# First batch of an attention and feed-forward kernel: the turned input kept and put back, sums of a half in 128 columns, one weight piece moved

**Profiler page.** The page is one execution under the profiler, slowest core; times in us unless marked ns, Lnnn a source line. Parts: engine busy times, 40 slices in busy tenths (PEclk is TensorE's granted clock), DMA queues, the critical chain, the costliest instruction groups (busy, mean ns, idle before and its releaser), DMA issues.

```text
span 324.7 us, 7458 instructions
## 1 busy us (share of the span) xinstructions
PE 312.7 (96%) x2805; PEld 286.3 (88%) x2805; DVE 198.1 (61%) x400; ACT 190.9 (59%) x533; POOL 182.9 (56%) x226
## 2 busy tenths in 40 slices
PE   7899999999999799999999999999999999999995
PEld 3677888988989798997899998997899999999994
DVE  2768858866878476767767376767765232333322
ACT  2585998888885325658754315658665215666630
POOL 3478999685969513356549402455548414555640
PEclk9999999999999999999999999999999999999999
DMA  5827265465553201132222302132222202323002
GB/s 138 274 39 229 70 192 166 131 203 144 128 133 104 85 2 65 34 99 65 66 67 67 98 2 67 32 99 65 53 81 99 67 32 67 97 78 86 2 0 67
DMA packets 30706, 29.14 MB, mean 90 GB/s; under 512 B 13008, under 2 KB 19536, under 8 KB 30672
## 3 DMA queue, kind: packets, MB, share of 16 engines
q1 hardware_dynamic: 29584, 28.54, 31.1%
q10 hardware_dynamic: 1088, 0.13, 0.3%
HBM read 26.56 MB, written 2.10 MB: 88 GB/s over the span
## 4 chain that ended last, share of the span: by engine, by line
PE 69%; DVE 13%; ACT 11%; issue 3%; DMA 1%; POOL 1%; SPq 0%; DVEq 0%; POOLq 0%; ACTq 0%
PE f_ps L531 13%; PE f_ps L532 12%; PE f_ps L534 12%; ACT w_raw L885 6%; PE f_ps L555 4%; PE f_ps L556 4%; PE f_ps L557 4%; DVE e L718 2%; DVE max L701 2%; DVE e L713 2%; PE s_ps L555 2%; PE s_ps L556 2%; PE s_ps L557 2%; PE s_ps L487 2%; PE s_ps L499 2%
## 5 line engine op out<-in xcount | busy, mean ns | idle before, releaser
L531 PE MATMUL f_ps<-xn_hi,w_hi 128*128 128x256 f32 x448 | 128.5, 288 | 2.5 <-issue 1.6
L532 PE MATMUL f_ps<-xn_hi,w_lo 128*128 128x256 f32 x448 | 126.0, 282 | 0.0
L534 PE MATMUL f_ps<-xn_lo,w_hi 128*128 128x256 f32 x432 | 122.0, 282 | 0.0
L1014 POOL TENSOR_TENSOR w_lo<-w_raw,w_hi 128x512 fp32r<-128x512 f32 x78 | 100.1, 1289 | 35.9 <-DVE w_hi L758 35.4
L885 ACT ACTIVATE w_raw<-w_raw,scl 128x128 f32<-128x128 f32 x344 | 107.0, 390 | 1.3 <-DMA w_raw<-w_dram 1.3
L531 PEld LDWEIGHTS f_ps<-xn_hi,w_hi 128*128 128x128 f32 x448 | 84.8, 189 | 10.0 <-issue 9.2
L532 PEld LDWEIGHTS f_ps<-xn_hi,w_lo 128*128 128x128 f32 x448 | 84.3, 188 | 0.0
L534 PEld LDWEIGHTS f_ps<-xn_lo,w_hi 128*128 128x128 f32 x432 | 81.1, 188 | 0.0
L1046 POOL TENSOR_TENSOR h_lo<-h,h_hi 128x256 fp32r<-128x256 f32 x56 | 41.3, 737 | 68.1 <-ACT h_hi L922 65.8
L735 DVE SCALAR_TENSOR_TENSOR tg<-th,f_ps 128x256 f32<-128x256 f32 x56 | 23.4, 419 | 74.1 <-ACT th L913 74.0
L913 ACT ACTIVATE th<-f_ps 128x256 f32<-128x256 f32 x56 | 21.1, 377 | 52.8 <-PE f_ps L534 48.3
(11 more groups left out here) (137 smaller groups left out, 399.3 us busy)
## 6 DMA issues: line engine op xcount, KB each, us to landing
w_raw<-w_dram SPq DMA_DIRECT2D x87, 256.0 KB, 2.7
xs<-xr_dram SPq DMA_DIRECT2D x8, 256.0 KB, 4.2
out_dram<-xs SPq DMA_DIRECT2D x6, 256.0 KB, 2.2
kt<-kd_dram SPq DMA_DIRECT2D x28, 32.0 KB, 2.6
out_dram<-xs SPq DMA_DIRECT2D x4, 128.0 KB, 1.9
vp<-vd_dram SPq DMA_DIRECT2D x16, 16.0 KB, 2.6
e<-sel_dram SPq DMA_DIRECT2D x2, 64.0 KB, 2.8
e<-mask_dram SPq DMA_DIRECT2D x1, 128.0 KB, 3.9
```

Source lines behind the costliest of these rows:

```text
L531: pe.matmul(dst, w_hi[:, ring, kind, o, :], xn_hi[:, b % 2, o, :], start=(o == 0), stop=False)
L532: pe.matmul(dst, w_lo[:, ring, kind, o, :], xn_hi[:, b % 2, o, :], start=False, stop=False)
L534: last = pe.matmul(dst, w_hi[:, ring, kind, o, :], xn_lo[:, b % 2, o, :], start=False, stop=(o == OCTS - 1))
L1014: pool.tensor_tensor(w_lo[:, slot, kind, :, :], w_raw[:, kind, k % RAW, :, :], w_hi[:, slot, kind, :, :].bitcast(F32), ALU.subtract).then_ ...
```

**Starting point.**

| | before |
|---|---|
| time, median of 3 runs | 325.41 us (325.34 to 325.57) |
| the profiled execution's own time | 326.46 us |
| its span in the profile | 324.7 us |
| TensorE busy | 312.7 us (96%) |
| VectorE busy | 198.1 us (61%) |
| ScalarE busy | 190.9 us (59%) |
| GpSimd busy | 182.9 us (56%) |
| granted TensorE clock | 1.00 in every stretch looked at |

**Reference program.**

```python
# x (4, 256, 512), ctx (4, 64, 128): 32 heads of 16, 8 key/value heads, keys = values = ctx
xn = layernorm(x)
scores = einsum('bsgrd,btgd->bgrst', xn, ctx) / 4 + mask          # mask (256, 64)
x = x + einsum('bgrst,btgd->bsgrd', softmax(scores), ctx)
# feed-forward, 512 -> 1792 -> 512, weights stored as values and 128x128 block scales
xf = layernorm(x)
g, u = xf @ dequant(w1).T, xf @ dequant(w3).T
x = x + (silu(g) * u) @ dequant(w2).T
```

**Patch.**

- Keeping the input: after the first turn of batch 0, ScalarE copies each half's turned input from its bank into a part of `xs` that batch 2 will use later (`keep`); after the fourth exponent and piece 5 it writes them into the banks that take the sum (`bring_again`). `sum_turn_input` is gone, and TensorE accumulates the attention on what ScalarE wrote. The load of batch 2's input waits for that, and GpSimd's `half_add` no longer waits for `xs_read`.
- Sums: the four octets of a half are gathered in the same 128 columns, each octet with its own pattern of ones (`ones_q`, three more memsets), with twice as many matmuls of half the columns. VectorE's first transpose of a half reads 128 columns and not 512.
- Order on GpSimd: `early(6)` stands behind `root_of(2)` and `root_of(3)`, and `early(8)` behind `roots_of(1, 0)`.

```diff
+        def kept(j):
+            return xs[:, :, 2 * S + j * TILE:2 * S + (j + 1) * TILE]
...
@@ sync, loads @@
                 if k in (5, 9):
+                    if k == 5:
+                        sp.wait_ge(x_again, 2)
                     load_x((k + 3) // 4)
...
@@ tensor @@
             def half_sums(j, i):
                 pe.wait_ge(e_done, 2 if j == 0 else 3 + i)
                 weights = half_exp(j, i)[1]
-                sums = half_out(j)[1][:, i * S:(i + 1) * S]
-                for r in range(4):
-                    last = pe.matmul(sums[32 * r:32 * r + 32, :], ones_p[:, :, :].rearrange("p w d -> p (w d)"), weights[:, r, :],
-                                     start=True, stop=True, skip_group_check=True)
+                sums = half_out(j)[1][:, 0:TILE]
+                patterns = ones_q[:, :, :].rearrange("p o x -> p (o x)")
+                for o in range(2):
+                    for r in range(4):
+                        last = pe.matmul(sums[32 * r:32 * r + 32, :], patterns[:, 32 * (2 * i + o):32 * (2 * i + o + 1)],
+                                         weights[:, r, o * TILE:(o + 1) * TILE], start=(i == 0 and o == 0),
+                                         stop=(i == 1 and o == 1), skip_group_check=True)
...
-            def sum_turn_input(j):
-                for o in range(OCTS):
-                    last = pe.matmul(t_bank(0, 1, j, True)[:, o * P:(o + 1) * P], xs[:, o, tokens(0, j)], ident[:, :],
-                                     start=(o == 0), stop=False, skip_group_check=True)
-                last.then_inc(xs_read, 1)
-
-            def sum_turn_attention(j):
+            def sum_turn(j):
+                pe.wait_ge(x_again, j + 1)
                 pe.wait_ge(a_done, 2 * j + 2)
...
@@ vector @@
+                else:
+                    dve.wait_ge(x_kept, k + 1)
                 dve.tensor_scalar(x_tok[:, k % 2, :], t_bank(b, which, j, True), mv[:, k, 0:1], rstd[:, k:k + 1],
...
-                link(dve.transpose(blocks, sums.rearrange("p (a c) -> p a c", c=32)))
-                link(dve.reciprocal(inv[:, :, :], blocks.rearrange("p a (w d) -> p a w d", w=2)[:, :, :, 0]))
+                link(dve.transpose(blocks, sums[:, 0:TILE].rearrange("p (a c) -> p a c", c=32)))
+                link(dve.reciprocal(inv[:, :, :].rearrange("p (o a) w -> p o a w", o=OCTS),
+                                    blocks.rearrange("p a (o z) -> p o a z", z=8)[:, :, :, 0:2]))
...
@@ scalar @@
+            def keep(j):
+                act.wait_ge(ln_stat, j + 1)
+                act.activation(kept(j), t_bank(0, 0, j).rearrange("p (o t) -> p o t", o=OCTS), ACT.Copy).then_inc(x_kept, 1)
+
+            def bring_again(j):
+                if j == 0:
+                    act.wait_ge(x_kept, 2)
+                    act.wait_ge(e_done, 4)
+                act.activation(t_bank(0, 1, j, True).rearrange("p (o t) -> p o t", o=OCTS), kept(j), ACT.Copy).then_inc(x_again, 1)
...
+            keep(0)
+            keep(1)
             first_half(0, 0)
...
             half_exponent(1, 1)
-            early(5, 6, 7, 8)
+            early(5)
+            bring_again(0)
+            bring_again(1)
+            early(6, 7, 8)
             high_half(0, 0)
...
@@ gpsimd @@
-            for m in range(7):
+            for m in range(6):
                 early(m)
             root_of(2)
             root_of(3)
-            for m in range(7, EARLY):
-                early(m)
+            early(6)
+            early(7)
             roots_of(1, 0)
+            early(8)
```

More of the change, by code:

```diff
@@ L136, in build @@
         ones_p = sb("ones_p", [P, 2, 16])
+        ones_q = sb("ones_q", [P, OCTS, 40])
         spare = sb("spare", [P, 2])
@@ L216, in build @@
         xn_lo_done = sem("xn_lo_done")
-        xs_read = sem("xs_read")
+        x_kept = sem("x_kept")
+        x_again = sem("x_again")
         tok_done = sem("tok_done")
@@ L617, in _ @@
             for j in range(2):
-                sum_turn_input(j)
-                sum_turn_attention(j)
+                sum_turn(j)
             for j in range(2):
@@ L685, in half_weigh @@
                 values, sums = half_out(j)
-                blocks = xn[:, 2 * j:2 * j + 2, :].rearrange("p o s -> p (o s)").rearrange("p (a c) -> p a c", c=32)
+                blocks = xn[:, 2 * j:2 * j + 2, :].rearrange("p o s -> p (o s)")[:, 0:TILE].rearrange("p (a c) -> p a c", c=32)
                 inverse = x_tok[:, j, :]
                 dve.wait_ge(sums_done, j + 1)
-                link(dve.transpose(blocks, sums.rearrange("p (a c) -> p a c", c=32)))
-                link(dve.reciprocal(inv[:, :, :], blocks.rearrange("p a (w d) -> p a w d", w=2)[:, :, :, 0]))
+                link(dve.transpose(blocks, sums[:, 0:TILE].rearrange("p (a c) -> p a c", c=32)))
+                link(dve.reciprocal(inv[:, :, :].rearrange("p (o a) w -> p o a w", o=OCTS),
+                                    blocks.rearrange("p a (o z) -> p o a z", z=8)[:, :, :, 0:2]))
                 link(dve.transpose(inverse.rearrange("p (a w d) -> p a w d", w=2, d=16),
@@ L806, in _ @@
             normalise(0, 0, 1)
-            dve.wait_ge(const_pool, 8)
+            dve.wait_ge(const_pool, 11)
             token_maxima(0)
@@ L1006, in half_add @@
                 pool.wait_ge(x_turned, j + 1)
-                pool.wait_ge(xs_read, j + 1)
                 stream = xs[:, :, tokens(0, j)]
@@ L1062, in _ @@
             pool.memset(tops[:, :, :, :, :], 0.0).then_inc(const_pool, 1)
+            pool.memset(ones_q[:, :, :], 0.0).then_inc(const_pool, 1)
+            pool.wait_ge(const_pool, 5)
             pool.memset(ones_p[0:64, 0, :], 1.0).then_inc(const_pool, 1)
             pool.memset(ones_p[0:64, 1, :], 0.0).then_inc(const_pool, 1)
-            pool.wait_ge(const_pool, 6)
+            pool.memset(ones_q[0:64, :, 0:1], 1.0).then_inc(const_pool, 1)
+            pool.wait_ge(const_pool, 8)
             pool.memset(ones_p[64:128, 0, :], 0.0).then_inc(const_pool, 1)
             pool.memset(ones_p[64:128, 1, :], 1.0).then_inc(const_pool, 1)
-            pool.wait_ge(const_pool, 8)
+            pool.memset(ones_q[64:128, :, 1:2], 1.0).then_inc(const_pool, 1)
+            pool.wait_ge(const_pool, 11)
             pool.wait_ge(pick_done, 1)
```

**After the run.** The edit hardly moved the run time (-0.17%).

The changed kernel takes 324.90 us in the median of 12 runs (324.65 to 325.36) against 325.55 us (325.25 to 325.88) for the kernel before beside it: ratio 0.9983, 95% interval 0.9975 to 0.9991, or 0.65 us less. The predicted range was 323.8 to 325.0 us, so the time lies inside it; but 0.17% less also lies in the band of 0.2% that had been given a chance of 0.21, while "faster" had 0.70.

A forecast was written before the change was run, and what follows sets the result against it. VectorE's weighings and TensorE's matmuls ahead of the first feed-forward step were taken to bind together; shortening both starts the second statistics 1.1 us sooner, so 325.4 - 1.1 = 324.3 us, range 323.8 to 325.0.

The forecast's parts named there:

- Two tied chains, both to shrink: Ahead of the first feed-forward step, VectorE's weighings and TensorE's matmuls both had to shrink; second statistics 1.1 us sooner.
- The size of the transpose: VectorE's transpose of the sums, 512 to 128 columns: 0.72 us to about 0.2, twice; second weighing ends near 26.95 us.
- The hand-over behind it: After the second weighing's end near 26.95 us, TensorE's last product ends near 28.0 and the statistics start near 28.1.
- ScalarE's copies in the gap ahead of the weight load: Two late copies of 0.60 us each, fitting ScalarE's 1.26 us wait after the fifth piece, done near 26.0 us.
- The sixth weight piece behind the powers: Ahead of the first step, this order keeps GpSimd free for the powers; it reaches the step's pieces about 0.8 us later.
- GpSimd's lag absorbed: At the first step's pieces GpSimd comes about 0.8 us later; most of this lag was expected to be absorbed.
- The strongest other side: Third weight set's next loads land late, ScalarE's chain behind 38 us stalls 2 us or more; about 326.3 us; slower 0.09.

**Why the prediction was right in its direction and too large in its size.**

The kernel was predicted to take 324.3 us, 1.1 us less than before; it took 324.90 us, 0.65 us less. The main cause of the 0.65 us: in the stretch ahead of the first feed-forward step, VectorE's two weighings and TensorE's matmuls with input and attention took the same time side by side, and the change shortened both. VectorE's chain lost 0.79 us, since its transpose of the sums took 0.32 us for 128 columns and not 0.72 for 512, twice; TensorE's chain lost the two rounds of matmuls with the input, since ScalarE now writes the input into the banks. With the sums in 128 columns alone the kernel took 325.34 us, with the input put back alone 325.59 us, beside 325.45 us of the kernel before; both intervals hold 1.0. Both together took 324.90 us against 325.55, and with VectorE's first transposes left out as well 324.22 us.

- **Two tied chains, both to shrink: right.** In the trace of before TensorE's last product with the attention started at 28.03 us, 0.09 us behind the end of the second weighing, and had no gap ahead of it. Such a hand-over looks like a TensorE that is bound by itself and like one that is bound by VectorE, and here it was both: 7.57 us from the first sums to the second statistics became 7.50 with the sums in 128 columns alone, 7.62 with the input put back alone and 6.83 with both.
- **The size of the transpose: wrong, and this is the term that failed.** I took 0.72 us for 512 columns down to "about 0.2" for 128, nearly in proportion, and so 1.05 us for the pair of weighings. The transpose took 0.32 us: 0.40 us for 384 columns less is 1.04 ns a column, and by these two widths 0.19 us is left that does not shrink. Per weighing that saves 0.40 us and not 0.52; the pair gave 0.79 us. The trace of before already had a third width, in the attention of the later batches:

```profile
53.52 0.45 DVE L724 STREAM_TRANSPOSE sums_t<-s_ps 128x256 f32<-128x256 f32 x1 [0.52 <-PE s_ps L502]
```

From 0.72 us for 512 columns and 0.45 for 256 an estimate for 128 is 0.31 to 0.32 us, so the miss could have been avoided. The Trainium skill, "VectorE: DVE Perf Modes", section "The TRN2 errata — SBUF-src ops pay a fixed extra latency per instruction", gives a VectorE operation from PSUM to SBUF, without a faster mode, as 120 + columns cycles at 0.96 GHz; by that an estimate for 512 and 128 columns is 0.66 and 0.26 us. The trace has 0.72 and 0.32, each 0.06 us longer, and agrees on the difference of 0.40 us.
- **The hand-over behind it: slightly short.** I had the second statistics 1.15 us behind the end of the second weighing. It was 1.26 us before and 1.31 after, where TensorE had stopped and had to be released. With the smaller saving on the transposes, 0.74 us of the predicted 1.1 was left at the second statistics.
- **ScalarE's copies in the gap ahead of the weight load: right, but with less room than I saw.** I had the two late copies done near 26.0 us, ahead of the second weighing; they took 1.11 us and were done at 25.75 us. What I left out is that TensorE's first product with the attention needs the first of them: its weights waited 0.35 us for that copy. This cost nothing, as TensorE's next product waited for the second weighing. With VectorE's first transposes left out, the profile's chain led through that copy and the two products and no longer through the weighings, so the copies stand at the edge of binding. The pieces behind the copies started 0.44 us sooner than before, but that is not shown to be the change's doing, as the loads land earlier or later from trace to trace: with the input put back alone the piece behind the copies waited another 0.66 us for its load.
- **The sixth weight piece behind the powers (GpSimd's part of the two normalisings): harmless but not needed.** With the old order on GpSimd the stretch from the first sums to the first step took 11.90 us against 11.88, in one trace each.
- **GpSimd's lag absorbed: mostly right.** I had GpSimd reach the steps' pieces 0.8 us later without much harm. They start at 39.11 us and not 38.02, 1.1 us later, and TensorE has no new wait from it. Of a lead of 0.73 us at the first gate (VectorE's instruction on the gate product of a step, one in each of 56 steps) 0.61 was left at the last one; most of it went between the ninth gate (0.71) and the fifteenth (0.62). The lag is a poor explanation: with GpSimd's new order and no first transpose the lead stayed (1.44, then 1.45 us). With the sums alone it grew (0.07, then 0.15), and with GpSimd's old order too (0.71, then 0.79). Leads move by up to 0.12 us over the 55 steps from the first gate to the last between single traces, and what moved this one stays open.
- **The strongest other side, a stall of ScalarE for 2 us or more behind late weight loads: did not come.** ScalarE's waits for weights were 1.3 us in all before and 0.3 us after, but that is no merit of the change: they were 2.2 us with the sums alone, with the input put back alone and without the first transposes. In the last of these ScalarE waited 1.10 us for the load ahead of the piece at 44.04 us, and the kernel kept its whole lead. So a stall of this size at that place cost nothing; whether one of 2 us or more would have cost its full length, as I assumed, no trace shows.

The measured 324.90 us lies in the range of 323.8 to 325.0 us, near its upper end, since the range left room for a smaller gain than the likeliest one. The mechanism held; the size missed, with 0.65 us where 1.1 were forecast.

**What to carry to other kernels.**

Where an engine runs without a gap and yet takes up a result within a tenth of a microsecond of its release, two chains may be tied there. Here shortening one gave nothing (ratios 1.0004 and 1.0002), and only a change to both showed what the stretch was worth. Cost a narrower instruction with its fixed part, from two widths of the same operation in the trace, and not in proportion to its columns. Compare two traces from an instruction that both have ahead of the change to one that both have behind it: the spans here differed by 1.7 us for a change of 0.65 us, as the end of one execution, behind its last VectorE instruction, took 0.96 us longer.

**What the runs showed of the hardware.**

- Splitting matmuls with a 32-column weight tile into twice as many of half the columns cost nothing that counts: 16 instructions of 256 columns took 1.07 us and 32 of 128 columns 1.08 us.
- VectorE's transpose of fp32 blocks out of PSUM, 128 partitions: 0.72 us for 512 columns, 0.45 us for 256, 0.32 us for 128.
- From VectorE's last instruction to the end of the span it was 2.3 us in five traces and 3.26 us in one, in which one of the last stores took 2.8 us to land and not 1.9 to 2.0.
- The mean granted TensorE clock was 0.99 in three of twelve runs of the changed kernel with GpSimd's old order, which took 329.2 to 329.5 us where the others took 324.7 to 326.9 us. No trace of such a run was kept, so where the clock fell stays open.
